# Turning softmax probabilities by transposing DMAs instead of TensorE in a cross-attention and expert kernel

## The chip, the core and the metric

One core of a Trainium2 chip runs the whole program. The metric is the device time of one execution in microseconds; the median of three runs of the kernel before is 762.41 us (762.19 to 762.47).

## What is computed

The reference is a cross-attention layer followed by a mixture of experts, both with a residual, on 16 sequences of 128 tokens with 256 features:

```
q, k, v = LN(x) WQ^T + bQ, ctx WK^T + bK, ctx WV^T + bV   # 16 heads of 64
S = q k^T / 8, masked keys replaced by -32767
x = x + softmax(S) v WO^T + bO
w, e = top 4 of 8 of softmax(LN(x) router), w normalised
x = x + sum over the 4 chosen experts of w * gelu(LN(x) up_e) down_e
```

Precision is that of float32: every large product is made of three float16 products, high by high, high by low and low by high, of operands split into a float16 high half and a float16 rest.

## The kernel before, in words

The attention works on **pairs** of sequences (i = 0 to 7) and in each on four groups of four heads (g = 0 to 3): 32 **slots** (i, g), numbered n = 4i + g. Each engine has its own function `slot(i, g)`, and the order inside it is written by hand; loops over i = 2 to 6 repeat it. A slot works on several steps at once. TensorE's slot n makes the scores of n (L539), turns the normalised result z of step n - 2 (L555), turns the probabilities of step n - 1, projects q of step n + 3, multiplies z of n - 2 by WO (`wo`), projects k of n + 3, makes P V of step n - 1 (`pv`), and projects v of n + 3. `three` (L523 to L525) issues the three partial products of each. In slot 3 the router's logits of the pair before are made ahead of `pv` from x2t, which a transposing DMA of SyncE (L437) has turned, and lists of tokens for the experts behind it; in slot 0 the next pair's normalised x is turned (L569) ahead of the v projection.

The probabilities travel so. VectorE adds the mask to the scores and finds each row's least value (`mask_scores`, L1133, one instruction a head, eight a slot). ScalarE takes the exponential (`exponentials`, L915). TensorE turns the four heads of one sequence (**image** below) into a PSUM bank in float32 (`p_transpose`, L563, twice a slot). ScalarE copies the bank into the float16 high half (`probs_high`, L924), and VectorE subtracts to get the low half (`probs_low` by `t_low`, L1116). Two PSUM banks, `trans_bank`, serve all such uses in turn (`bank_uses`, `open_t`), so a transpose waits until the use two before it has been read out. `probs` has two buffers, by the parity of g; `pt` has one.

Around this, VectorE reads out q and v (L1148, L1143), splits z (L1116, `zt_lo`), normalises the next x (`xn`, L1166), and does the routing (`route`, L1201 to L1264). ScalarE reads out k (L946) and the high half of v (L951), and scales and splits the experts' weights (`mat_scale`, `mat_high`). GpSimd takes reciprocal roots (`rstd`, L1686), low halves of the context (`ctx_low`, L1701) and of the weights (`mat_low`, L1708), the mask (`mask_penalty`, L1696), and the one-hot rows of the routed tokens (`find_rows`, 16 instructions at L394, then `find_blocks`). SyncE issues all loads and stores of this part. After slot 31 the experts begin: GpSimd gathers the rows of a tile of 256 tokens (L1794), SyncE turns them (L449), and TensorE multiplies. That part isn't touched by the change except for names of buffers.

## Time and profile before

| what | value |
|---|---|
| median of three runs | 762.41 us |
| the profiled execution | 759.76 us, of which 758.0 us are the span that the trace covers |
| TensorE (PE) busy in the span | 688.1 us, 91% |
| VectorE (DVE) busy | 451.2 us, 60% |
| ScalarE (ACT) busy | 440.4 us, 58% |
| GpSimd (POOL) busy | 334.1 us, 44% |
| chain that ended last | PE 74%, DVE 11%, ACT 6%, issue 5%, DMA 2% |

Times are microseconds from the start of the span. A row of a timeline has the start, the duration, the engine, the line and operation, the tile written and the tiles read, and in brackets how long the engine had been idle and what ended that. PE's rows are pipelined: matmuls that show 0.27 us each start 0.11 us apart. A row of a table by stretch has the stretch, its length, then for PE, PE's weight loads, DVE, ACT and POOL the busy time and the number of instructions, then TensorE's granted clock as a share of full speed, the mean share of the DMA engines and GB/s. A row of waits has the waiting engine and tile, what it waited for, and total us, times and longest. A row of groups has the number of instructions, their busy time in us and mean in ns, and the idle time ahead of them.

### The profile page before, as it was taken

What the parts mean: (1) busy time and instruction counts of PE and PEld (TensorE: products, weight loads), DVE (VectorE), ACT (ScalarE), POOL (GpSimd) and SP (SyncE); (2) the same over time, 40 slices, a digit from 0 to 9 for tenths busy, and PEclk for the clock granted to TensorE, in tenths of its full rate; (3) what the DMA queues carried; (4) which work ended last, traced back from release to release, by engine and by line L of the source; (5) the groups of instructions that cost most, each with busy time, mean ns of one, the idle gap of its engine ahead of it and who ended that gap; (6) DMA issues with size and microseconds to landing.
All of it is one profiled execution on the core that took longest, in us unless ns stands there. A gap on an engine that the chain in (4) does not pass through costs nothing.

```text
span 758.0 us, 21875 instructions
## 1 busy us (share of the span) xinstructions
PE 688.1 (91%) x7117; PEld 600.8 (79%) x7118; DVE 451.2 (60%) x1409; ACT 440.4 (58%) x1141; POOL 334.1 (44%) x359
## 2 busy tenths in 40 slices
PE   4889989899898989776999999999999999999995
PEld 3668878778787878665888888888888888888874
DVE  4768888888878788883568655444443333333322
ACT  4667877777777868562574555455544444444332
POOL 3103134737372928172554455345435544544422
PEclk9999999999999999998999999999999999999999
DMA  8400212131312112022765655466345533543531
GB/s 292 146 16 19 102 46 104 36 111 35 111 35 97 48 55 55 1 57 56 166 133 123 139 88 118 118 139 132 61 70 83 78 62 68 83 74 46 62 57 22
DMA packets 77718, 63.42 MB, mean 84 GB/s; under 512 B 50176, under 2 KB 72448, under 8 KB 75488
## 3 DMA queue, kind: packets, MB, share of 16 engines
q1 hardware_dynamic: 62880, 35.68, 18.4%
q0 software_dynamic: 13632, 18.62, 16.0%
q10 hardware_dynamic: 1152, 8.39, 3.2%
q8 instruction: 35, 0.57, 0.3%
q14 instruction: 19, 0.16, 0.1%
HBM read 37.77 MB, written 13.50 MB: 68 GB/s over the span
## 4 chain that ended last, share of the span: by engine, by line
PE 74%; DVE 11%; ACT 6%; issue 5%; DMA 2%; SPq 0%; DVEq 0%; POOLq 0%; POOL 0%; ACTq 0%
PE bank L523 23%; PE bank L525 22%; PE bank L524 22%; PE bank L563 3%; PE bank L539 2%; ACT probs L915 2%; DVE probs L1133 1%; DVE xn L1166 1%; ACT v_hi L951 1%; DVE zt_lo L1116 1%; PE bank L555 1%; ACT e_w L946 1%; ACT pt L924 1%; PE bank L569 1%; DVE e_w L1148 1%
## 5 line engine op out<-in xcount | busy, mean ns | idle before, releaser
L523 PE MATMUL bank<-moving,e_w 128*128 128x256 f16 (+1 forms) x880 | 234.4, 269 | 15.6 <-issue 5.7
L525 PE MATMUL bank<-moving,e_w 128*128 128x256 f16 (+1 forms) x880 | 234.5, 268 | 0.0
L524 PE MATMUL bank<-moving,e_w 128*128 128x256 f16 (+1 forms) x880 | 233.9, 268 | 0.0
L1494 DVE TENSOR_TENSOR pt<-probs 128x512 f16<-128x512 f32 (+1 forms) x156 | 100.5, 644 | 216.1 <-ACT probs L1063 216.1
L1062 ACT ACTIVATE probs<-bank 128x512 f16<-128x512 f32 (+1 forms) x156 | 87.2, 559 | 212.2 <-PE bank L525 211.2
L1805 POOL DMA_INDIRECT out<-y_rows,place_id x71 | 114.7, 1616 | 182.8 <-DVE y_rows L1503 151.5
L523 PE MATMUL bank<-e_w,probs 128*128 x568 | 155.0, 273 | 0.0
L524 PE MATMUL bank<-e_w,probs 128*128 x568 | 155.0, 273 | 0.0
L525 PE MATMUL bank<-e_w,pt 128*128 x568 | 154.8, 273 | 0.0
L523 PEld LDWEIGHTS bank<-moving,e_w 128*128 (+1 forms) x880 | 86.6, 98 | 31.9 <-issue 20.3
L915 ACT ACTIVATE probs<-probs,low 128x128 f32<-128x128 f32 x256 | 99.2, 391 | 7.3 <-DVE low L1133 7.3
L525 PEld LDWEIGHTS bank<-moving,e_w 128*128 (+1 forms) x880 | 86.7, 98 | 11.1 <-issue 0.3
L524 PEld LDWEIGHTS bank<-moving,e_w 128*128 (+1 forms) x880 | 86.8, 99 | 9.2
L1063 ACT ACTIVATE probs<-bank 128x512 f32<-128x512 f32 (+1 forms) x156 | 86.4, 554 | 0.0
L1794 POOL DMA_INDIRECT rows_in<-normed,place_id x71 | 73.6, 1037 | 26.1 <-issue 23.6
L524 PEld LDWEIGHTS bank<-e_w,probs 128*128 128x128 f16 x568 | 55.5, 98 | 7.9
L523 PEld LDWEIGHTS bank<-e_w,probs 128*128 128x128 f16 x568 | 55.5, 98 | 7.6 <-issue 0.2
L1686 POOL TENSOR_SCALAR ve<-mv 128x2 f32<-128x2 f32 x16 | 3.9, 243 | 130.7 <-DVE mv L1161 129.9
L924 ACT ACTIVATE pt<-bank 128x512 f16<-128x512 f32 x64 | 37.7, 589 | 39.5 <-PE bank L563 39.5
L525 PEld LDWEIGHTS bank<-e_w,pt 128*128 128x128 f16 x568 | 55.6, 98 | 5.8
L1133 DVE CUSTOM_DVE_ANT_0 probs<-bank,penalty 128x128 f32<-128x128 f32 x256 | 58.4, 284 | 1.4 <-PE bank L539 1.2
L394 POOL TENSOR_SCALAR e_w<-row_number,slot_float 128x128 f16<-128x128 f16 x96 | 57.7, 622 | 1.1 <-POOL slot_float L390 1.1
(218 smaller groups left out, 1320.2 us busy)
## 6 DMA issues: line engine op xcount, KB each, us to landing
stage<-in_expert_w SPq DMA_DIRECT2D x8, 1024.0 KB, 4.9
stage<-in_expert_w ACTq DMA_DIRECT2D x8, 1024.0 KB, 7.4
e_w<-in_attn_w SPq DMA_DIRECT2D x3, 768.0 KB, 8.1
rows_in<-in_x SPq DMA_DIRECT2D x8, 256.0 KB, 4.6
rows_in<-in_ctx_t SPq DMA_DIRECT2D x8, 256.0 KB, 2.7
x_res<-in_x SPq DMA_DIRECT2D x8, 256.0 KB, 2.9
out<-x SPq DMA_DIRECT2D x8, 256.0 KB, 2.2
normed<-x2h SPq DMA_DIRECT2D x8, 256.0 KB, 2.3
```

The costliest lines, as they stand in the source:

```text
L394: found = engine.tensor_scalar(in_row[:, n, :], row_number[:, :], slot_row[:, n:n + 1], None, ALU.is_equal)
L523: pe.matmul(dst, left_hi, right_hi, start=first, stop=False, skip_group_check=check)
L524: pe.matmul(dst, left_hi, right_lo, start=False, stop=False, skip_group_check=check)
L525: return pe.matmul(dst, left_lo, right_hi, start=False, stop=last, skip_group_check=check)
L915: act.activation(probs[:, par, b, j, :], probs[:, par, b, j, :], ACT.Exp, bias=low[:, par, n:n + 1], scale=-1.0, accum_out=total[:, par, n ...
L924: act.activation(pt_hi[:, b, :, :].rearrange("p a b -> p (a b)"), trans_bank[t_bank(i, g, f"p{b}")][:, :], ACT.Copy).then_inc(t_hi_done, 1)
L1062: act.activation(act_hi[:, q, :, 0:width], flat, ACT.Gelu_apprx_tanh, scale=1.0 / W_SCALE).then_inc(gelu_hi_done, 1)
L1063: act.activation(act_f[:, q % 2, :, 0:width], flat, ACT.Gelu_apprx_tanh, scale=1.0 / W_SCALE).then_inc(gelu_done, 1)
L1133: dve.tensor_tensor_reduce(out=probs[:, par, b, j, :], in0=src, in1=penalty[:, b, :], scale=1.0, scalar=MASKED, op0=ALU.add, op1=ALU.min, ...
L1494: dve.tensor_tensor(act_lo[:, q, :, 0:width], act_f[:, q % 2, :, 0:width], act_hi[:, q, :, 0:width], ALU.subtract).then_inc(act_ready, 1)
L1794: pool.indirect_dma_start(out=gathered[:, t % 2, sub, :], out_offset=None, in_=normed[0:tokens(t), :], in_offset=bass.IndirectOffsetOnAxis ...
L1805: pool.indirect_dma_start(out=out_flat[0:tokens(t), :], out_offset=bass.IndirectOffsetOnAxis(ap=place_id[:, places(t) + sub:places(t) + su ...
```

## The change

P is no longer turned on TensorE. ScalarE copies the exponentials from SBUF into the float16 high half as they lie, GpSimd subtracts for the low half, and SyncE turns high and low halves of an image together by one transposing DMA (eight blocks of 128x128 float16) into the operand of P V. `probs` now has one buffer and so do the halves; the turned operand has two, one of them in a place of `e_w` that the experts' weights need only later. `mask_scores` waits for GpSimd's low half of the step before (`p_split`), ScalarE's copy for the transposing DMA of the step before (`p_turned`), the DMA for the P V two steps back. The uses p0 and p1 of the PSUM banks are gone. GpSimd's `find_rows` is cut into four pieces between its new subtracts; the loads and stores of SyncE, once a row at the start of each pair, are spread over its slots.

```diff
 x2 = sb("x2", [P, 2, D], F32)
-probs = sb("probs", [P, 2, 2, GH, SEQ], F32)
-pt = sb("pt", [P, 2, 2, GH, SEQ], F16)
-pt_hi, pt_lo = pt[:, 0, :, :, :], pt[:, 1, :, :, :]
+probs_area = sb("probs_area", [P, 2, 2 * GH * SEQ], F32)
+probs = probs_area[:, 0, :].rearrange("p (b h k) -> p b h k", b=2, h=GH)
+halves = probs_area[:, 1, :].bitcast(F16).rearrange("p (b s h k) -> p b s h k", b=2, s=2, h=GH)
+pt_even = sb("pt_even", [P, 2 * 2 * GH * SEQ], F16)
+pt = [flat.rearrange("p (b s h q) -> p b s h q", b=2, s=2, h=GH)
+      for flat in (pt_even[:, :], e_w[:, SHARED - 1, 0, :])]
...
-    def trip(i):
-        if real_pair(i, 2):
+    def turn_probs(i, g):
...
+        n = HG * i + g
+        for b in range(2):
+            sp.wait_ge(p_split, 2 * n + b + 1)
+            apart(sp)
+            if not isinstance(n, int) or n >= 1:
+                sp.wait_ge(p_turned[b], 16 * n)
+                apart(sp)
+            if not isinstance(n, int) or n >= 2:
+                sp.wait_ge(pv_done, 2 * (n - 2) + b + 1)
+                apart(sp)
+            sp.dma_start_transpose(pt[g % 2][:, b, :, :, :].rearrange("p s h q -> p (s h) q"),
+                                   halves[:, b, :, :, :].rearrange("p s h k -> p (s h k)")).then_inc(p_turned[b], 16)
...
+    def slot(i, g):
+        if g == 0 and real_pair(i, 1) and not (isinstance(i, int) and i == 0):
+            sp.wait_ge(penalty_ready, i + 1)
+            apart(sp)
+            sp.dma_start(mask_in[:, :, :], two(mask_rows, i + 1)).then_inc(mask_loaded, 16)
+        if g == 1 and real_pair(i, 2):
+            sp.wait_ge(ctx_ready, i + 2)
+            apart(sp)
+            sp.dma_start(ctxt[:, :, :], ctx_rows[:, :, bass.ds((i + 2) * TOK, TOK)]).then_inc(ctx_loaded, 16)
+        if g == 1 and real_pair(i, -1) and (not isinstance(i, int) or i + 1 <= EARLY):
+            load_mat(i + 1)
+        turn_probs(i, g)
+        if g == 0 and real_pair(i, 2):
...
             sp.dma_start(x_in[:, :, :], two(x_rows, i + 2)).then_inc(x_loaded, 16)
-            sp.wait_ge(ctx_ready, i + 2)
-            apart(sp)
-            sp.dma_start(ctxt[:, :, :], ctx_rows[:, :, bass.ds((i + 2) * TOK, TOK)]).then_inc(ctx_loaded, 16)
-        if real_pair(i, -1):
+        if g == 1 and real_pair(i, -1):
...
             sp.dma_start(x_res[:, :, :], two(x_rows, i)).then_inc(res_loaded, 16)
+        if g == 2 and real_pair(i, -1):
             halves_out(i)
-        if real_pair(i, 2):
-            sp.wait_ge(penalty_ready, i + 2)
-            apart(sp)
-            sp.dma_start(mask_in[:, :, :], two(mask_rows, i + 2)).then_inc(mask_loaded, 16)
-        if not isinstance(i, int) or i + 2 <= EARLY:
-            load_mat(i + 2)
...
                                     z[:, b, 2 * j:2 * j + 2, :].rearrange("p a d -> p (a d)"), ident[:, :])
-        last.then_inc(t_full, 1)
...
-    def p_transpose(i, g, b):
-        dst = open_t(i, g, f"p{b}")
-        pe.wait_ge(exp_done, 8 * (HG * i + g - 1) + 4 * b + 4)
-        for j in range(GH):
-            last = pe.transpose(dst[:, j * SEQ:(j + 1) * SEQ], probs[:, (g - 1) % 2, b, j, :], ident[:, :])
...
         for b in range(2):
-            pe.wait_ge(t_lo_done, t_use(i, g, f"p{b}") + 1)
+            pe.wait_ge(p_turned[b], 16 * (HG * i + g))
+            part = pt[(g - 1) % 2]
...
                 v = slice(h * DK, (h + 1) * DK)
-                last = three(z_bank[:, (GH * b + j) * DK:(GH * b + j + 1) * DK], pt_hi[:, b, j, :],
-                             pt_lo[:, b, j, :], v_hi[:, b, v], v_lo[:, b, v], True, True)
+                last = three(z_bank[:, (GH * b + j) * DK:(GH * b + j + 1) * DK], part[:, b, 0, j, :],
+                             part[:, b, 1, j, :], v_hi[:, b, v], v_lo[:, b, v], True, True)
...
             z_transpose(i, g)
-        if real(i, g - 1):
-            p_transpose(i, g, 0)
...
-        if real(i, g - 1) and not real(i, g + 3):
-            p_transpose(i, g, 1)
...
             wo(i, g)
-        if real(i, g - 1) and real(i, g + 3):
-            p_transpose(i, g, 1)
...
             act.wait_ge(scored, 8 * (HG * i + g) + n + 1)
-            act.activation(probs[:, par, b, j, :], probs[:, par, b, j, :], ACT.Exp,
+            act.activation(probs[:, b, j, :], probs[:, b, j, :], ACT.Exp,
...
-        if not isinstance(i, int) or HG * i + g - 1 >= 1:
-            act.wait_ge(pv_done, 2 * (HG * i + g - 2) + b + 1)
-        act.wait_ge(t_full, t_use(i, g, f"p{b}") + 1)
-        act.activation(pt_hi[:, b, :, :].rearrange("p a b -> p (a b)"), trans_bank[t_bank(i, g, f"p{b}")][:, :],
-                       ACT.Copy).then_inc(t_hi_done, 1)
+        n = HG * i + g
+        if not isinstance(n, int) or n >= 1:
+            act.wait_ge(p_turned[b], 16 * n)
+        act.wait_ge(exp_done, 8 * n + 4 * b + 4)
+        act.activation(halves[:, b, 0, :, :], probs[:, b, :, :], ACT.Copy).then_inc(p_hi_done, 1)
...
         late = g == 0 and "ranks" in bank_uses(i, g)
-        if real(i, g) and not late:
-            exponentials(i, g, 0, range(0, GH // 2))
-        if real(i, g - 1):
-            probs_high(i, g, 0)
         if real(i, g):
-            exponentials(i, g, 0, range(0 if late else GH // 2, GH))
-        if real(i, g - 1) and late:
-            probs_high(i, g, 1)
-        if made(i) and late:
-            mat_scale(i, g, 1)
-            mat_high(i, g, 1)
+            exponentials(i, g, 0)
...
             keys_read_out(HG * i + g + 3, (g + 3) % HG)
-        if real(i, g - 1) and not late:
-            probs_high(i, g, 1)
...
             exponentials(i, g, 1, range(0, GH // 2))
+            probs_high(i, g, 0)
...
             t_high(i, g, "xn", xnt_hi[:, :, :].rearrange("p c (b t) -> p c b t", b=2))
+        if real(i, g + 3) and not late:
+            keys_read_out(HG * i + g + 3, (g + 3) % HG)
+        if real(i, g):
+            probs_high(i, g, 1)
...
             x2_high(i)
-        if real(i, g + 3) and not late:
-            keys_read_out(HG * i + g + 3, (g + 3) % HG)
-        if made(i) and not late:
+        if made(i):
...
             dve.wait_ge(scores_full, HG * i + g + 1)
-            if not isinstance(i, int) or HG * i + g >= 2:
...
-                dve.wait_ge(t_full, t_use(*((i, g - 1) if g else (i - 1, HG - 1)), "p1") + 1)
...
                 dve.wait_ge(penalty_ready, i + 1)
+            apart(dve)
+        if not isinstance(i, int) or HG * i + g >= 1:
+            dve.wait_ge(p_split, 2 * (HG * i + g) + b - 1)
...
             src = score_bank[j % 2][:, (2 * b + j // 2) * SEQ:(2 * b + j // 2 + 1) * SEQ]
-            dve.tensor_tensor_reduce(out=probs[:, par, b, j, :], in0=src, in1=penalty[:, b, :],
+            dve.tensor_tensor_reduce(out=probs[:, b, j, :], in0=src, in1=penalty[:, b, :],
...
             mask_scores(i, g, 1)
-        if real(i, g - 1) and places:
-            probs_low(i, g, 1)
...
             proj_read_out(*ahead, 0)
-        if real(i, g - 1) and not places:
-            probs_low(i, g, 0)
-            probs_low(i, g, 1)
...
+    def probs_low(i, g, b):
...
+        pool.wait_ge(p_hi_done, 2 * (HG * i + g) + b + 1)
+        apart(pool)
+        pool.tensor_tensor(halves[:, b, 1, :, :], probs[:, b, :, :], halves[:, b, 0, :, :],
+                           ALU.subtract).then_inc(p_split, 1)
...
             mat_low(i - 1, 2, 2)
+        lists = real_pair(i, -2) and real_pair(i, 0)
+        if g == 1 and lists:
+            if not isinstance(i, int) or i >= 3:
+                pool.wait_ge(t_full, t_use(i - 1, 3, "list") + 1)
+            find_rows(pool, i - 2, 0, 4)
+        if g == 2 and lists:
+            find_rows(pool, i - 2, 8, 4)
+        if g == 3 and lists:
+            find_blocks(pool, i - 2)
+        probs_low(i, g, 0)
+        if g == 1 and lists:
+            find_rows(pool, i - 2, 4, 4)
+        if g == 2 and lists:
+            find_rows(pool, i - 2, 12, 4)
...
             mask_penalty(i + 1)
+        probs_low(i, g, 1)
+        if g == 1 and real_pair(i, -1):
+            rstd(mv2, ve2, rs2, mv2_done, ve2_done, rs2_done, i - 1)
...
             ctx_low(i + 1)
-        if g == 1 and real_pair(i, -1):
-            rstd(mv2, ve2, rs2, mv2_done, ve2_done, rs2_done, i - 1)
-        if g == 1 and real_pair(i, -2) and real_pair(i, 0):
-            if not isinstance(i, int) or i >= 3:
-                pool.wait_ge(t_full, t_use(i - 1, 3, "list") + 1)
-            find_rows(pool, i - 2)
-            find_blocks(pool, i - 2)
```

How the order moves. GpSimd in slots 1 and 2 of a middle pair, before (`find_rows` is the row of 16; the wait in front of `ve` is for the statistics of x2):

```order
L1686 TENSOR_SCALAR ve<-mv 128x2
L1688 TENSOR_TENSOR rs<-ve,half 128x2
L1740 ISA
L388 ISA
L390 CAST slot_float<-slot_parts 128x32
L394 TENSOR_SCALAR e_w<-row_number,slot_float 128x128 x16
L401 TENSOR_TENSOR block_gap<-slot_float,block_start 128x256
```

and now:

```order
L393 CAST slot_float<-slot_parts 128x32
L397 TENSOR_SCALAR e_w<-row_number,slot_float 128x128 x4
L1712 ISA
L1714 TENSOR_TENSOR probs_area<-probs_area 128x512
L397 TENSOR_SCALAR e_w<-row_number,slot_float 128x128 x4
L1712 REGISTER_ALU
L1714 TENSOR_TENSOR probs_area<-probs_area 128x512
L1671 ISA
L1673 TENSOR_SCALAR ve<-mv 128x2
L1675 TENSOR_TENSOR rs<-ve,half 128x2
L397 TENSOR_SCALAR e_w<-row_number,slot_float 128x128 x4
L1712 ISA
```

Each subtract of P (L1714) stands behind a piece of `find_rows`, and the reciprocal root behind the second subtract.

SyncE from slot 2 to the end of a middle pair's loop, before:

```order
L437 DMA_TRANSPOSE x2t<-x2h 128x8x128
L439 ISA
L439 DMA normed<-x2h 128x2x512
L467 ISA
L467 DMA mask_in<-in_mask 128x2x128
```

and now:

```order
L467 DMA_TRANSPOSE pt_even<-probs_area 128x8x128
L459 REGISTER_ALU
L467 DMA_TRANSPOSE pt_even<-probs_area 128x8x128
L440 DMA_TRANSPOSE x2t<-x2h 128x8x128
L442 ISA
L442 DMA normed<-x2h 128x2x512
```

The transpose of x2 stands behind both transposes of P of slot 2.

## Rows read from the trace of the kernel before

**Rows 1.** Busy time of each engine in three stretches of the span.
```profile
75.98:84.59 8.61, 8.61 (x102) 7.55 (x101) 6.76 (x26) 7.82 (x27) 1.16 (x1) 1.00 0.41 154
102.16:303.03 200.87, 182.18 (x2186) 160.77 (x2185) 169.75 (x644) 151.66 (x501) 106.17 (x150) 0.99 0.21 66
303.03:317.23 14.20, 10.81 (x112) 9.10 (x110) 11.15 (x40) 6.99 (x25) 3.86 (x2) 0.88 0.01 2
```

**Rows 2.** The same for the four slots g = 0, 1, 2, 3 of a middle pair.
```profile
222.55:234.73 12.18, 9.47 (x112) 8.40 (x110) 10.85 (x40) 8.20 (x27) 4.78 (x4) 1.00 0.14 32
194.49:204.36 9.87, 8.66 (x103) 7.54 (x100) 8.62 (x34) 6.99 (x25) 1.17 (x1) 1.00 0.36 137
204.36:213.03 8.67, 8.67 (x102) 7.55 (x101) 7.86 (x31) 6.91 (x25) 6.83 (x13) 1.00 0.20 60
213.03:222.55 9.52, 9.37 (x130) 8.40 (x129) 6.83 (x28) 8.18 (x28) 8.80 (x14) 1.00 0.22 55
```

**Rows 3.** What TensorE waited for in the five middle pairs, 102.2 to 303 us.
```profile
PE bank L569 <- DVE xn L1166: 6.5, 5, 2.0
PE bank L563 <- DVE collected L1270: 6.4, 4, 1.6
PE bank L523 <- DVE zt_lo L1116: 5.3, 7, 1.2
```

**Rows 4.** Timeline of TensorE: the four P transposes of one image and what follows.
```profile
209.18 0.60 PE L563 MATMUL bank<-ident,probs 128*128 128x128 f32 x4
209.61 0.27 PE L523 MATMUL bank<-moving,e_w 128*128 128x256 f16 x1
```

**Rows 5.** Groups of instructions by line, 60 to 290 us.
```profile
L915 ACT ACTIVATE probs<-probs,low 128x128 f32<-128x128 f32 x188 | 72.9, 392 | 5.6 <-DVE low L1133 5.6
...
L394 POOL TENSOR_SCALAR e_w<-row_number,slot_float 128x128 f16<-128x128 f16 x68 | 40.8, 621 | 0.9 <-POOL slot_float L390 0.9
...
L1116 DVE TENSOR_TENSOR pt<-bank,pt 128x512 f16<-128x512 f32 x47 | 32.2, 687 | 13.1 <-ACT pt L924 13.1
L924 ACT ACTIVATE pt<-bank 128x512 f16<-128x512 f32 x47 | 27.7, 590 | 29.4 <-PE bank L563 29.4
...
L1701 POOL TENSOR_TENSOR moving<-rows_in,moving 128x512 f16<-128x512 f32 x6 | 7.0, 1165 | 23.5 <-ACT moving L960 23.5
...
L968 ACT ACTIVATE x2h<-y_bias 128x512 f16<-128x512 f32 x5 | 3.1, 627 | 0.6 <-DVE y_bias L1166 0.2
```

**Rows 6.** The transposing DMA of line 437, issue and landing.
```profile
L437 SPq DMA_TRANSPOSE x2t<-x2h x8: 1243/1244/1342, 93.6 to 370.1; - x8
...
DMA to landing us min/median/max: 3.1/3.1/3.9
```

**Rows 7.** Timeline of GpSimd and VectorE, the same VectorE instruction twice.
```profile
222.14 2.14 POOL L1708 TENSOR_TENSOR e_w<-stage,e_w  x1
223.49 0.93 DVE L1217 SCALAR_TENSOR_TENSOR tied<-lead,tie 128x128 f32<-128x128 f32 x1
...
340.84 0.29 DVE L1217 SCALAR_TENSOR_TENSOR tied<-lead,tie 128x128 f32<-128x128 f32 x1
```

**Rows 8.** Timeline of VectorE in slot 0 of a middle pair.
```profile
228.67 0.25 DVE L1161 BATCH_NORM_AGGREGATE mv<-bn 128x2 f32<-128x6 f32 x2
...
231.47 1.20 DVE L1166 TENSOR_SCALAR xn<-rows_in,mv,rs 128x256 f32<-128x256 f32 x2
...
237.85 0.28 DVE L1133 CUSTOM_DVE_ANT_0 probs<-bank,penalty 128x128 f32<-128x128 f32 x1
```

**Rows 9.** Timeline of GpSimd from slot (7, 1) to the first gather.
```profile
326.29 0.24 POOL L1686 TENSOR_SCALAR ve<-mv 128x2 f32<-128x2 f32 x1 [19.40 <-DVE mv L1161]
...
341.99 1.24 POOL L1794 DMA_INDIRECT rows_in<-normed,place_id  x1 [0.42 <-issue]
```

**Rows 10.** Timeline of the second slot of all: TensorE and VectorE.
```profile
41.09 0.68 DVE L1148 SCALAR_TENSOR_TENSOR e_w<-bank,bq_neg 128x512 f32<-128x512 f32 x1
...
42.51 0.19 PE L523 MATMUL bank<-v_hi,pt 128*128 128x64 f16 x1 [3.25 <-DVE pt L1116]
```

More of the change, by code:

```diff
@@ L93, in bank_uses @@
         uses.append("z")
-    if real(i, group - 1):
-        uses += ["p0", "p1"]
     if group == 3 and real_pair(i, -1):
@@ L333, in xattn_ffn @@
         exp_done = sem("exp_done")
+        p_hi_done, p_split = sem("p_hi_done"), sem("p_split")
+        p_turned = [sem(f"p_turned{b}") for b in range(2)]
         inv_done = sem("inv_done")
@@ L1014, in slot @@
                     act.activation(weight[:, :, :], shifted[:, :, :], ACT.Exp, scale=1.0 / W_SCALE).then_inc(gates_exped, 1)
-                if made(i) and not late:
+                if made(i):
                     mat_high(i, g, 1)
@@ L1079, in _ @@
             z_high(0)
-            for b in range(2):
-                probs_high(PAIRS, 0, b)
             gelu(0, 0)
```

29 lines of the change are left out of this document (12 added, 17 removed).

## The prediction

> **What bounds the kernel now.** I read the table by stretch first, then TensorE's waits, then timelines of one pair. The five middle pairs take 200.87 us, of which TensorE is busy 182.18 [rows 1]. Slot by slot [rows 2]: slot 2 is TensorE alone (8.67 us busy in 8.67), as is slot (1, 1) (8.61 in 8.61 [rows 1]); slot 3 nearly (9.37 in 9.52); slots 0 and 1 are not (9.47 in 12.18, 8.66 in 9.87), and there VectorE is the busiest (10.85 and 8.62). The waits agree: of TensorE's idle time in the middle pairs, 6.5 us go to xn, 6.4 to the transposes of P waiting for a bank that VectorE reads out late, 5.3 to zt_lo [rows 3]. So TensorE's time counts whole in slots 2 and 3 and in the early pairs, while in slots 0 and 1 a chain through VectorE sets the pace. The experts' half is untouched and stays as it is.
>
> **What goes.** Four transposes of an image take TensorE 0.43 us (next work starts 0.43 behind them [rows 4]); two images make 0.87 a slot, 31 slots outside the very first. VectorE loses two subtracts, which show 0.687 us each [rows 5] and take 0.61 from start to start, 1.2 a slot. ScalarE keeps both copies, now from SBUF: 0.627 instead of 0.590, by its copies of each kind [rows 5]; 0.07 us a slot, hidden while ScalarE is busy only 6.91 us in slot 2's 8.67 [rows 2].
>
> **What comes, and where it lies.** GpSimd gets two subtracts of 128x512 a slot, 1.165 us each by its own subtract of that shape [rows 5]. Its sum in a pair was 21.6 us of 40.2 [rows 2]; now 30.9, the closest it has been. SyncE gets two transposing DMAs a slot: the one of the same shape that is there takes 1.24 us to issue and lands 3.1 us after its start, 3.9 at worst [rows 6]. Does P arrive in time? Count from the start of slot 2's scores. Masks start at 1.2, eight exponentials cost ScalarE about 0.385 each (0.392 shown [rows 5]) and start behind z's copy at 2.3. The first image's high half is ready at 5.1 and the second's at 7.2. GpSimd has eight rows of `find_rows` in this slot, 0.62 each [rows 5], 2.5 us for each four, so the low halves end at about 6.3 and 9.9, and the DMAs land at 9.4 and 13.0. The next slot starts at 7.8 and reaches P V 5.5 later, its second image at 5.9, that is 13.7. It fits, with 0.7 to spare: P V waits nowhere if a landing stays below some 3.8 us. Behind it in SyncE's queue stands x2's transpose, issued at 11.2, landed at 14.3; the logits want it at 13.3. Before, it was early. That is about 1.0 us lost a pair in slot 3, a wait made by the queue, and nothing behind covers it.
>
> **One pair, slot by slot.** Slot 2: 8.67 - 0.87, 7.8. Slot 3: 9.52 - 0.87 + 1.0, 9.65, or 9.1 if part of the stall falls in what was idle. Slot 0 runs at VectorE's pace, which has a toll: while GpSimd subtracts, a VectorE instruction with two SBUF operands stands still. L1217 takes 0.93 us when GpSimd's 2.14 us subtract is running and 0.29 when not [rows 7]. GpSimd's subtract of the weights now comes behind P's second one and ends about 0.7 later, so L1217 waits 0.7 more; VectorE gains 0.6 by its first subtract gone. From there the stretch from the statistics (ends 228.92) to the end of xn (232.67) is 3.75 us [rows 8]. It would shrink by the second subtract and a wait, but xn itself, a two-port instruction, meets the next weight subtract, which follows the reciprocal root directly: root 1.0, subtract 2.1, rest of xn 0.5, again 3.6. Slot 0: 12.05. Slot 1: from xn's end to the first mask is 5.2 us [rows 8], all of it VectorE, and TensorE waits for the zt_lo behind it. It loses only the 0.43 of transposes behind that wait, so 9.4. But P's second subtract now lies among the routing steps with two SBUF operands and can hold one for up to 1.2. I take half: 10.0. The sum is 39.4 to 39.5 against 40.24; I take a gain of **0.9** a pair. Bounds: 1.9 if no routing step is held and the x2 stall is half covered; nothing if all are held.
>
> The Trainium skill (GPSIMD Engine Reference, section 8, Key points) says that GpSimd shares its SBUF interfaces with VectorE and contends with instructions in a two-port mode or with two SBUF inputs. The trace agrees (0.93 against 0.29), and it speaks against this change: without the rule the middle pairs would gain what the third case below gives, with it only the figure above.
>
> **The sum.** Early: in slot (0, 1) TensorE stood 3.25 us for P's low half, until 42.51; now it goes on once q is read out (41.09 plus 0.6 [rows 10]), and v follows P V at 41.7 in place of 43.8: 2.1. The six PE-bound slots (0, 2) to (1, 3): 6 x 0.87 = 5.2, less one x2 stall of 0.9. Together 6.4. Middle: 5 x 0.9 = 4.5. Slot (7, 0) lasts 14.20 us at a clock of 0.88 [rows 1], since transposes of P wait for the late bank and the clock drops; with them gone q is projected at once and WO's wait is what is left: 1.2. From slot (7, 1), which starts at 317.23 [rows 1], to the first gather, 341.99 [rows 9], GpSimd is the chain before and stays it: it waits until the root at 326.29 [rows 9], 9.1 us, and then does sixteen rows, blocks and gather without a pause. Now the rows start some 1.5 into the slot, but six subtracts, 7.0 us, stand among them: 8.5 in place of 9.1, gain 0.6. The gather, its turning and the experts are as they were. Total 6.4 + 4.5 + 1.2 + 0.6 = **12.7 us**. The profiled execution goes from 759.76 to 747.1, its span from 758.0 to 745.3; the median runs 2.65 us above the profiled one, so 762.41 - 12.7 = 749.7.
>
> **The rivals.**
> A. *The forecast*, TensorE's relief kept where it was the bound, mostly lost in slots 0 and 1: 744 to 756. Chance 0.45.
> B. *TensorE's relief comes through.* xn isn't held, the routing steps aren't either, slots 0 and 1 give 1.8 and 0.5: 2.5 a pair instead of 0.9, so 8 us more: 741, with parts of the end better too 737. For it: VectorE loses 1.2 us a slot in the very slots where it is the bound. Against it: the collisions of rows 7 and 8 need only the order of GpSimd's queue, which the change keeps in slot 0. Chance 0.19.
> C. *GpSimd and the one buffer take the middle.* With 30.9 us of work in 39, and each mask waiting for GpSimd's subtract of the step before, GpSimd's waits (for the statistics, for ScalarE's copy) begin to hold masks. If that adds 1.9 a pair to my sum, the middle loses 1.0 a pair: 759. If also the early slots, where GpSimd is nearly idle (1.16 us in (1, 1) [rows 1]), gain less: 762. Chance 0.20, a third of it over the old time.
> D. *Slower: the turned P comes late.* Two transposes of P and one of x2 go through one queue among loads of 1 MB; 3.1 is the landing of a lone one. The spare is 0.7, so this decides from 3.8 us on. At 5.5 us each of the 16 slots that TensorE bounds (six early, slots 2 and 3 of five pairs) loses 1.7, 27 us, and gains 12.7: 777; at 4.8, 766. Against it: the worst of the eight is 3.9, and a load of 1 MB goes out in slot 1 only. Chance 0.16, four fifths of it over the old time.
> That the transposes remain in some form is excluded: the order shows none of them on TensorE.
>
> The Trainium skill (VectorE: DVE Perf Modes, section The three transpose paths) gives 1309 ns for a 128x128 block by the DMA's crossbar against 390 on TensorE. Taken block after block, an estimate by that page is 10.5 us for the eight blocks, 21 a slot, and case D in the extreme, over 1100 us for the kernel. The row has 3.1 us for eight, so its blocks don't follow each other at that rate, and the sum goes by the row.
>
> **How the numbers follow.** The predicted time is A's, 749.7. The range takes in A and C, most of B and D's near half: 740 to 766, which leaves out some 0.17. About 0.2% (1.5 us) is what a measurement of this kernel can tell from no change, so faster means below 760.9. Faster: 0.45 + 0.19 + 0.08 of C + 0.01 of D = 0.73. Same: 0.05 of C and 0.02 of D, 0.07. Slower: 0.07 of C and 0.13 of D, 0.20.
>
> **What would show it.** Slots like (1, 1) at 7.8 us instead of 8.61 with TensorE busy throughout: the relief is real. Pairs of 39.4 us; TensorE waiting some 1 us for x2t in slot 3, xn and zt_lo its other waits, and L1217 above 1 us. No wait of P V for its DMA, landings of 3.1 to 3.9. GpSimd 410 us busy. I am wrong if P V waits for landings (D), if masks wait for GpSimd's subtract (C), or if pairs come below 38.3 (B).

## The result, and the profile after

The changed kernel takes 766.38 us (median of 5; 765.45 to 772.07) against 762.19 of the kernel before beside it (761.71 to 762.47): ratio 1.0073, 95% interval 1.004 to 1.0106. The ratio is one of means and goes by seven executions of the changed kernel (770.31 and 766.53 besides the five), which is why it is more than the 1.0055 of the medians. By the medians the kernel is slower by 4.2 us where 12.7 less were forecast. The profiled execution is the longest of them all (772.07, span 770.1): it is 5.7 us over the median, and where in it these lie is not known.

The same stretches as [rows 1, 2], in the changed kernel: the five middle pairs, then slots 0 to 3 of pair 5. Columns: start:end and length, busy time of PE, PEld, DVE, ACT and POOL, granted TensorE clock, DMA share, GB/s.

```profile
104.02:313.75 209.73, 173.23 (x2026) 146.91 (x2026) 165.99 (x605) 152.79 (x501) 156.93 (x192) 0.95 0.51 114
229.55:243.90 14.35, 10.27 (x105) 8.53 (x102) 12.28 (x40) 7.76 (x27) 6.50 (x6) 0.84 0.22 46
243.90:253.09 9.19, 8.85 (x96) 7.64 (x93) 8.39 (x29) 7.69 (x26) 7.26 (x11) 0.87 0.63 171
253.09:260.99 7.90, 7.79 (x94) 6.67 (x93) 5.89 (x27) 7.21 (x25) 7.82 (x12) 1.00 0.75 166
260.99:271.36 10.37, 8.66 (x121) 7.43 (x120) 6.44 (x26) 7.85 (x26) 9.81 (x13) 1.00 0.61 126
```

TensorE did lose its work: it is busy 173.23 us in the middle pairs instead of 182.18, and slot 2 takes 7.90 instead of 8.67. But the middle pairs are 8.9 us longer. In this pair the loss lies in slot 0, 14.35 instead of 12.18 us, and 0.9 in slot 3; pairs 2 and 6 have it for the most part in slot 1, 12.05 instead of 9.3 and 9.9. TensorE's waits in that stretch (total, times, longest) say for what, to be read against [rows 3]:

```profile
PE bank L548 <- DVE zt_lo L1116: 15.0, 15, 2.6
PE bank L587 <- DVE xn L1166: 14.8, 5, 3.0
PE bank L548 <- DMA x2t<-x2h: 6.2, 5, 1.5
```

The wait for `collected` is gone with the P transposes; xn costs 8.3 us more, zt_lo 9.7, and x2t is new. The timelines of GpSimd and VectorE around xn in slot (5, 0) show where the first of these comes from:

```profile
235.70 0.22 POOL L1673 TENSOR_SCALAR ve<-mv 128x2 f32<-128x2 f32 x1 [4.18 <-DVE mv L1161]
236.00 0.72 POOL L1675 TENSOR_TENSOR rs<-ve,half 128x2 f32<-128x2 f32 x1
236.69 2.12 POOL L1695 TENSOR_TENSOR e_w<-stage,e_w  x1
238.82 1.15 POOL L1714 TENSOR_TENSOR probs_area<-probs_area 128x512 f16<-128x512 f32 x1
...
236.91 3.22 DVE L1166 TENSOR_SCALAR xn<-rows_in,mv,rs 128x256 f32<-128x256 f32 x2
```

The two instructions of xn took 1.20 us before [rows 8]. Now the first stands until GpSimd's matrix subtract (L1695, 2.12 us) ends at 238.81, and the second until P's first low half (L1714), which follows without a gap, ends at 239.97. VectorE's relief is there too: xn starts 7.36 us into the slot, before it was 8.92. The hold takes 2.0 us and the relief gives 1.6, so xn ends only 0.5 us later in the slot than before. TensorE, which now arrives sooner, stands 2.95 us, and the clock of the slot falls to 0.84, part of it at the lower of its two levels: the v projection's matmuls behind the wait start 0.21 us apart instead of 0.11. From the end of xn to the end of the slot it takes 3.8 us instead of 2.1, and that is the other 1.7 us of slot 0's 2.2.

### The profile page after: what moved, and what is told of

It is laid out like the page before. It is cut to its first block, busy times and chain, and to the rows that moved or that the text cites. A ratio compares the mean times of both kernels' runs of the same rounds, so it can differ in the third digit from the quotient of the medians.

```text
span 770.1 us, 21688 instructions
## 1 busy us (share of the span) xinstructions
PE 676.1 (88%) x6861; PEld 580.6 (75%) x6862; DVE 437.7 (57%) x1345; ACT 442.9 (58%) x1141; POOL 410.3 (53%) x423
## 4 chain that ended last, share of the span: by engine, by line
PE 62%; DVE 12%; issue 9%; POOL 6%; ACT 5%; DMA 5%; SPq 1%; DVEq 0%; POOLq 0%; ACTq 0%
PE bank L548 20%; PE bank L550 19%; PE bank L549 19%; POOL e_w L397 3%; DVE probs_area L1133 2%; POOL probs_area L1714 2%; DMA x2t<-x2h 2%; ACT probs_area L925 2%; DVE xn L1166 1%; PE bank L564 1%; PE bank L587 1%; DVE tied L1217 1%; ACT v_hi L961 1%; DMA e_w<-probs_area 1%; DVE zt_lo L1116 1%
## 5 line engine op out<-in xcount | busy, mean ns | idle before, releaser
L1483 DVE TENSOR_TENSOR pt_even<-probs_area 128x512 f16<-128x512 f32 (+1 forms) x156 | 100.4, 643 | 216.1 <-ACT probs_area L1065 216.0
L1064 ACT ACTIVATE probs_area<-bank 128x512 f16<-128x512 f32 (+1 forms) x156 | 87.2, 559 | 213.3 <-PE bank L550 213.3
L549 PE MATMUL bank<-e_w,probs_area 128*128 x568 | 155.1, 273 | 0.0
L548 PE MATMUL bank<-e_w,probs_area 128*128 x568 | 155.0, 273 | 0.0
L550 PE MATMUL bank<-e_w,pt_even 128*128 x568 | 154.8, 273 | 0.0
L1714 POOL TENSOR_TENSOR probs_area<-probs_area 128x512 f16<-128x512 f32 x64 | 74.2, 1160 | 76.9 <-ACT probs_area L935 76.0
L925 ACT ACTIVATE probs_area<-probs_area,low 128x128 f32<-128x128 f32 x256 | 99.0, 390 | 22.6 <-DVE low L1133 22.5
L1065 ACT ACTIVATE probs_area<-bank 128x512 f32<-128x512 f32 (+1 forms) x156 | 86.5, 554 | 0.0
L549 PEld LDWEIGHTS bank<-e_w,probs_area 128*128 128x128 f16 x568 | 55.5, 98 | 8.3 <-issue 0.5
L548 PEld LDWEIGHTS bank<-e_w,probs_area 128*128 128x128 f16 x568 | 55.5, 98 | 7.6 <-issue 0.2
L550 PEld LDWEIGHTS bank<-e_w,pt_even 128*128 128x128 f16 x568 | 55.6, 98 | 5.8
L1133 DVE CUSTOM_DVE_ANT_0 probs_area<-bank,penalty 128x128 f32<-128x128 f32 x256 | 58.4, 283 | 2.5 <-PE bank L564 2.3
```

The lines of the kernel that those rows point to most:

```text
L548: pe.matmul(dst, left_hi, right_hi, start=first, stop=False, skip_group_check=check)
L549: pe.matmul(dst, left_hi, right_lo, start=False, stop=False, skip_group_check=check)
L550: return pe.matmul(dst, left_lo, right_hi, start=False, stop=last, skip_group_check=check)
L925: act.activation(probs[:, b, j, :], probs[:, b, j, :], ACT.Exp, bias=low[:, par, n:n + 1], scale=-1.0, accum_out=total[:, par, n:n + 1]).t ...
L1064: act.activation(act_hi[:, q, :, 0:width], flat, ACT.Gelu_apprx_tanh, scale=1.0 / W_SCALE).then_inc(gelu_hi_done, 1)
L1065: act.activation(act_f[:, q % 2, :, 0:width], flat, ACT.Gelu_apprx_tanh, scale=1.0 / W_SCALE).then_inc(gelu_done, 1)
```

## Experiments

Each run was timed beside the kernel before; the times are medians, and the ratio, of means, is to the kernel before, with its 95% interval. Lengths of slots are of the profiled execution.

**1. GpSimd's matrix subtract between P's two low halves.** In GpSimd's slot 0:

```diff
-                if g == 0 and real_pair(i, -1) and real_pair(i, 0):
-                    mat_low(i - 1, 2, 2)
 ...
                 probs_low(i, g, 0)
+                if g == 0 and real_pair(i, -1) and real_pair(i, 0):
+                    mat_low(i - 1, 2, 2)
```

> The changed kernel with one step of GpSimd in slot 0 put elsewhere: the subtract of the expert matrix's second half (2.12 us) runs between P's two subtracts instead of ahead of the first, in a stretch in which GpSimd is idle for 3.6 us. Theory 1 (the two instructions of xn stand while a subtract of GpSimd runs): xn starts free at about +7.4 us of slot 0 and takes 0.7 to 1.3 us instead of 3.2, TensorE's wait for it falls from 2.95 to about 1.1 us in each of six slots, 11 us in all: about 755. Theory 2 on top (the half clock behind that wait goes with it, 1.3 us of v projection, 0.4 of transposes, up to 1 of scores): up to 20 us, 746 to 750. Rival (xn is late for its statistics and its place on VectorE, GpSimd's subtract does not touch it): xn still takes over 2 us, 764 to 768.

762.96 us, 1.0005 (0.9993 to 1.0017). xn is free (0.73 us) and slot 0 of pair 5 takes 10.13 us. But slot 1 takes 13.39, at a clock of 0.87: there the subtract meets the routing steps, and one that takes 0.18 us stands 2.06.

```profile
234.36 2.13 POOL L1695 TENSOR_TENSOR e_w<-stage,e_w  x1
234.46 2.06 DVE L1245 TENSOR_TENSOR values<-gate,values 128x16 f16<-128x16 f32 x1
```

The hold moved with the subtract. The time fell by 3.4 us, not by the 11 to 20 of the two theories, and lies outside the rival's range too: the mechanism stands, its price was too high, since slot 1 took most of it back.

**2. x2's transposing DMA between the two P transposes** of slot 2 in SyncE's queue (`halves_out` split, its transpose issued ahead of b = 1).

> The changed kernel with x2's transposing DMA issued between the two P transposes of slot 2 instead of behind both. Theory 3 (x2 turned comes late because SyncE issues it behind P): the wait for x2t goes (6.2 us at five places, and one more pair outside that stretch), 5 to 8 us in all: 758 to 761, unless P's second half, now behind it in the queue, comes late to P V. Rival (the place after it ends later anyway, by VectorE and GpSimd in slot 0): the 6 us of waits go and return at zt_lo or xn of the next slot, 765 to 767.

767.08 us, 1.0054 (1.0034 to 1.0073): nothing gained. The wait for x2t is gone and slot 3 takes 8.66 us, yet slot (5, 0) takes 15.18: zt_lo is waited for 2.05 us at its start. Slot 3's end comes sooner, and with it the place where VectorE's L1225 (L1220 in the changed kernel) stands 2.10 us under the matrix subtract that closes GpSimd's slot 3. The rival was right (its range ended at 767).

**3. The kernel before, with a longer subtract**: one of the two quarters of the matrix that `mat_low(i - 1, 2, 2)` subtracts is done once more ahead of it on GpSimd.

```diff
...
+                    pool.tensor_tensor(mat_part(i - 1, 1, 2, 1), mat_staged(i - 1, 2, 1), mat_part(i - 1, 0, 2, 1),
+                                       ALU.subtract).then_inc(twice, 1)
+                    pool.wait_ge(twice, i)
                     mat_low(i - 1, 2, 2)
```

> The kernel before, with a quarter of the expert matrix's subtract in slot 0 done twice on GpSimd (about 1.1 us more, in front of the subtract itself; the values are the same). GpSimd is idle for 3.7 us behind it. Theory 1 (hold): xn, which starts 0.7 us before that subtract ends, now stands 1.1 us more, and TensorE's wait of 1.3 us becomes 2.4: 6 slots, plus 6 to 8 us, and if the half clock comes with it up to plus 15: 769 to 777. Rival (no hold, GpSimd has room): 762 to 763.

770.50 us, 1.0104 (1.0083 to 1.0124): 8.0 us more, out of 1.16 us of GpSimd's idle time in front of the xn of six slots. A longer stretch of subtracts at this place is enough for a loss, without the change:

```profile
237.79 1.16 POOL L1730 TENSOR_TENSOR e_w<-stage,e_w  x1
239.13 2.12 POOL L1709 TENSOR_TENSOR e_w<-stage,e_w  x1 [0.18 <-POOL e_w L1730]
...
239.19 2.52 DVE L1167 TENSOR_SCALAR xn<-rows_in,mv,rs 128x256 f32<-128x256 f32 x2
```

Slot (5, 0) goes from 12.18 to 13.48 us, as much as xn is held longer (2.52 instead of 1.20), with TensorE's clock at 1.00.

**4. Filler matmuls ahead of the wait for xn**, 24 of 128x256, to keep TensorE's clock up.

> The changed kernel with 24 matmuls of 128x256 whose results nobody reads, on TensorE in front of its wait for xn in slot 0 (2.6 us of work at 0.107 us each in a wait of 2.95 us; the transposes overwrite their bank). Theory 2 (the halved clock behind the wait is itself a large part of the loss): the granted clock of the middle slots 0 and 1 goes from 0.84 to 0.88 back to 0.97 or more, the 12 matmuls of the v projection are spaced 0.11 instead of 0.21 us, the scores take 1.2 instead of 2.1 us: 2 to 2.8 us a slot, 12 to 17 us in all: 749 to 754. Rival (the time is in the wait alone, the slower matmuls are covered by VectorE's lateness in slot 1): 764 to 768.

768.59 us, 1.0072 (1.0046 to 1.0097): no gain, and 0.6 us above even the rival's range. The clock is back at 1.00 and slot (5, 0) takes 12.61 us, 1.7 less; slot (5, 1) takes 10.38, 1.2 more, since it waits 2.59 us for zt_lo. The rows are these two slots, and slot (6, 1) of the changed kernel without fillers:

```profile
228.95:241.56 12.61, 11.17 (x128) 9.68 (x126) 11.81 (x38) 6.60 (x24) 6.14 (x5) 1.00 0.21 42
241.56:251.94 10.38, 7.79 (x95) 6.67 (x92) 9.48 (x34) 8.79 (x28) 7.75 (x11) 1.00 0.60 151
```
```profile
283.98:296.03 12.05, 9.46 (x95) 7.57 (x93) 9.35 (x34) 8.78 (x28) 9.22 (x13) 0.86 0.53 138
```

The theory of the clock fell as it was put, 12 to 17 us: most of what the lower level costs in slot 0, VectorE's chain gives back in slot 1. The two slots together take 22.99 instead of 23.54 us. But the lower level isn't free. The pairs 3 to 5 of the changed kernel have it behind the wait for xn (slot 0 14.06 to 14.35, slot 1 9.2 to 9.4) and lie 0.3 to 0.5 us over the 22.99; pairs 2 and 6 (slot 0 12.84 and 12.62, slot 1 12.05) have it behind a wait of 2.6 us for zt_lo, where nothing covers it: from there to slot 2 TensorE takes 6.40 us, and 4.73 in run 4, so their sums are 24.9 and 24.7. The executions point the same way: the two of the changed kernel with a mean clock of 0.966 took 770.3 and 772.1 us, the five with 0.970 to 0.972 took 765.5 to 766.9. That the medians of this run and of the changed kernel still agree was not followed further.

**5. P's low halves on VectorE** (0.69 us each), the rest as changed.

> The changed kernel with P's low halves subtracted by VectorE (about 0.69 us each, as its x2 subtract of the same shape) instead of GpSimd (1.16 us); the transposing DMAs stay, TensorE has no P transposes. Theory 1 (GpSimd's 64 subtracts hold VectorE, themselves and by pushing the matrix subtract into xn): with GpSimd back to its old load, xn takes 1.2 us as before, TensorE's wait for it is 1 to 1.5 us, slot 0 takes 12.0 to 12.5 instead of 14.1 us: 750 to 757. Rival (turning P by DMA and giving up the P transposes does not pay of itself, since VectorE's order in slots 0 and 1 sets their length): no better than the changed kernel, 763 to 768, VectorE busy 480 us again.

756.33 us, 0.991 (0.9881 to 0.9939): 10 us under the changed kernel and 6.3 under the one before, within the expected range. Slot (5, 0) takes 11.52 us. xn does not take the 1.2 expected but 2.38: VectorE reaches it 0.22 us after the start of the matrix subtract (223.49 and 223.27), where it was 1.4 us after it in the kernel before. Only P's part of the hold is gone, and L1214 and L1217 take 0.28 each instead of 0.97 and 1.17.

**6. The matrix subtract at the head of slot 0 on GpSimd**, and, in two further runs, this with the edit of run 2, and with that and P's low halves on VectorE.

> The changed kernel with the expert matrix's second subtract (2.12 us) at the head of slot 0 on GpSimd, ahead of the rstd of x, in a stretch in which GpSimd waits 4.2 us for mv and VectorE reads mostly PSUM. Theory 1 in the form that the first experiment left (the hold falls on whatever SBUF-to-SBUF instruction VectorE has under the subtract, so where it lies decides): xn is free (0.73 to 1.2 us, wait 0.5 us) and, other than there, slot 1 stays at 9.2 to 9.9 us instead of 13.6; slot 0 is 10.1 to 10.6; pairs of 37.5 to 38.5 against 41.9: 738 to 748. Rival (slot 1 is late of itself once slot 0 is short, since z, the routing steps and v_lo take VectorE as long as before): slot 1 again over 13 us and 760 to 764.

> The same with x2's transposing DMA between the two P transposes as well. Theory 3 with theory 1: slot 3 is 8.7 instead of 9.9 us and nothing after it takes that back, 4 to 7 us under the run with the matrix subtract alone. Rival (slot 3 only meets VectorE's and GpSimd's last steps sooner: the 1.2 us come back as a wait for zt_lo in slot 0, as they did before): within 1 us of that run.

> P's low halves on VectorE, the matrix subtract at the head of slot 0 and x2's transpose between P's. If GpSimd's subtracts of P still cost by themselves where they now lie (the routing steps of slots 0 and 3), this is under the same kernel with them on GpSimd by 2 to 6 us: 734 to 745. If VectorE's own busy time now sets slots 0 and 1, it is above it by 2 to 8 us: 745 to 755.

771.12 us, 1.0121 (1.0102 to 1.014); 775.01, 1.0154 (1.0116 to 1.0192); 772.00, 1.0129 (1.0088 to 1.017). All three missed, on the slow side. xn is free, but the two matrix subtracts now follow one another, and the last steps that pick the experts, on which zt_lo waits in VectorE's order, stand under them:

```profile
230.70 2.10 DVE L1220 SCALAR_TENSOR_TENSOR lead<-lead,tied 128x128 f32<-128x128 f32 x1
```

It takes 0.29 when it is free. "GpSimd is idle there" was the wrong test; what VectorE runs at the time is the right one.

**7. The matrix subtract gated**: ahead of the root, but only once VectorE has passed those steps. On GpSimd, in three kernels: with P's low halves on VectorE, in the changed kernel, and in the kernel before.

```diff
+                if g == 0 and real_pair(i, -1) and real_pair(i, 0):
+                    if not isinstance(i, int) or i >= 2:
+                        pool.wait_ge(routing, ROUTE_STEPS * (i - 2) + (ROUTE_PICKED - 1))
+                    mat_low(i - 1, 2, 2)
                 if "xn" in bank_uses(i, g):
                     rstd(mv1, ve1, rs1, mv1_done, ve1_done, rs1_done, i + 1)
-                if g == 0 and real_pair(i, -1) and real_pair(i, 0):
-                    mat_low(i - 1, 2, 2)
```

> The changed kernel, low halves on GpSimd, with the same gated place for the matrix subtract. It parts the two kinds of hold: what is left of the loss is P's own subtracts. If only the pushed matrix subtract matters: xn at 0.73 us, slot 0 at 10 to 10.8, slot 1 at 9.2 to 9.9: 744 to 750. If P's own subtracts hold the routing steps between slots 0 and 1 (1.1 us each on L1260 and L1264, as the two runs with a short slot 0 showed): slot 1 at 12.5 to 13.5, 757 to 764.

> The kernel before with the same gated place for the matrix subtract, to tell how much of a gain belongs to this step alone. xn there takes 1.20 us of which 0.47 are held, in six slots: 2 to 4 us off, 758.5 to 760.5. Rival (TensorE's wait of 1.3 us is otherwise covered, nothing gained, or the gate makes it late): 762 to 764.

> P's low halves on VectorE, and GpSimd's second matrix subtract (2.13 us) ahead of the rstd of x but only after VectorE's last routing step of the pair (picked), so that over it VectorE evicts PSUM, masks and takes statistics. Hold theory (a GpSimd tensor subtract stands VectorE's SBUF-to-SBUF steps of two inputs or per-partition scalars, and only those): xn 0.73 instead of 2.38 us, the steps L1217 to L1226 free, slot 0 some 10.0 to 10.8 instead of 11.5 us, and of the 1.6 us some may come back in slot 1: 743 to 751, at or under 756.3 less 5. Rival (any VectorE step stands, PSUM readers too): zt_lo 2 us later, slot 0 13 us as in the ungated order: 765 to 772.

The changed kernel: 754.98 us, 0.989 (0.9869 to 0.9912), 11.4 less than without the gate, between the two cases set out. The kernel before: 756.87, 0.9917 (0.9897 to 0.9938), 6.0 less and so more than the 2 to 4 expected, since beside slot 0 of the middle pairs (11.70 for 12.18) the slots (2, 0) and (7, 0) are 2.0 and 2.1 us shorter. With P's low halves on VectorE: 762.30, 0.9983 (0.9953 to 1.0013), from 755.8 to 767.5 in its twelve runs.

GpSimd's timeline and VectorE's, from the gated changed kernel, slot (5, 0):

```profile
223.40 2.13 POOL L1695 TENSOR_TENSOR e_w<-stage,e_w  x1 [1.51 <-DVE picked L1226]
...
223.36 0.69 DVE L1116 TENSOR_TENSOR zt_lo<-bank,zt_hi 128x512 f16<-128x512 f32 x1
223.96 0.28 DVE L1133 CUSTOM_DVE_ANT_0 probs_area<-bank,penalty 128x128 f32<-128x128 f32 x1
...
224.80 0.75 DVE L1154 BATCH_NORM_STATS2 bn<-rows_in 128x6 f32<-128x256 f32 x2
...
227.28 0.73 DVE L1166 TENSOR_SCALAR xn<-rows_in,mv,rs 128x256 f32<-128x256 f32 x2
```

Over the same subtract, instructions with an operand in PSUM (L1116, L1133) and the statistics run at their full pace: the hold is one of certain instructions, not of the engine. Nor is it one of everything that reads and writes SBUF alone. In slot (2, 0) of run 3, under one matrix subtract, a reduce and a reciprocal pass and a step with two SBUF inputs stands (free, it takes 0.17):

```profile
116.45 2.28 POOL L1709 TENSOR_TENSOR e_w<-stage,e_w  x1 [0.18 <-POOL e_w L1730]
116.67 0.16 DVE L1234 TENSOR_REDUCE mass<-chosen 128x2 f32<-128x16 f32 x1
116.75 0.19 DVE L1281 RECIPROCAL inv<-total 128x8 f32<-128x8 f32 x1
...
117.65 1.12 DVE L1238 SCALAR_TENSOR_TENSOR gate<-chosen,inv_mass 128x16 f32<-128x16 f32 x1
```

What is left of P's own holds in the gated changed kernel stands a little later, and slot (5, 1) takes 12.22 us:

```profile
231.25 1.10 DVE L1260 TENSOR_SCALAR slot_parts<-slot_of 128x16 int32<-128x16 int32 x1
232.39 0.17 DVE L1262 TENSOR_SCALAR slot_parts<-slot_of 128x16 int32<-128x16 int32 x1
232.60 1.20 DVE L1264 TENSOR_TENSOR picked_sum<-picked_sum,picked 128x8 f16<-128x8 f16 x2
...
231.17 1.16 POOL L1714 TENSOR_TENSOR probs_area<-probs_area 128x512 f16<-128x512 f32 x1 [0.81 <-ACT probs_area L935]
232.62 1.16 POOL L1688 TENSOR_TENSOR moving<-rows_in,moving 128x512 f16<-128x512 f32 x1 [0.29 <-ACT moving L970]
```

The third kernel is a miss, 11 us above the theory's range and 2.7 below the rival's. Its profiled execution is the longest of the twelve (767.54). In it slot 0 came as expected (9.83 us, xn 0.73), but slot 1 took 14.15 at a clock of 0.76: VectorE stands idle for 1.07 us ahead of P's first low half, until ScalarE's high half is there, and L1264 takes 1.20 for its two instructions instead of 0.36. TensorE waits 3.33 us for zt_lo, and from there to slot 2 it takes 7.43 us, in run 5 4.73. The clock goes with the time in all twelve: the three shortest (755.8 to 757.2) have a mean of 0.967 to 0.973, the five longest 0.946 to 0.959. Why its times scatter so, and lie 6 us over run 5 at the median, was not settled.

**8. On top of the gate.** Three edits of the changed kernel (24 fillers ahead of the wait for zt_lo in slot 1; zt_lo ahead of the first masks in VectorE's slot 1; both with run 2's edit), and the second of them in the kernel before.

```diff
                     if g == 1 and real_pair(i, -1):
+                        for _ in range(24):
+                            pe.matmul(z_bank[:, 0:256], w_hi[:, 0, 0:P], w_hi[:, 0, 0:256], start=True, stop=True)
...
+                first = g == 1 and real_pair(i, -1)
-                if real(i, g) and not places:
+                if real(i, g) and not places and not first:
                     mask_scores(i, g, 0)
...
```

> The changed kernel with the gated matrix subtract, and 24 matmuls of 128x256 that nobody reads (2.6 us at 0.107) on TensorE ahead of its wait for zt_lo in slot 1 (2.8 us there, granted clock of that slot 0.86). If the half clock behind the wait costs time of its own: the clock of slot 1 goes to 1.00, the slot from 12.2 to 10.6 to 11.2 us, 5 to 8 us in all: 747 to 750. If what runs at the half clock is only waited for by nobody (VectorE late in any case): slot 1 stays within 0.3 us or slot 2 takes it back: 753 to 757.

> The changed kernel with the gated matrix subtract, and VectorE in slot 1 subtracts zt_lo ahead of the first four masks instead of behind them. If VectorE's order is what makes zt_lo late: it comes 0.8 us or more earlier, TensorE's wait of 2.8 us in slot 1 falls to 1.3 to 2.0, and the half clock with it: 1 to 2.5 us a pair, 743 to 750. If the lateness is handed on (ScalarE's exponentials start 0.7 us later and P with them): 753 to 757.

> The three together (zt_lo first and fillers in slot 1, x2's transpose between P's). If clock and order both count, and the wait for x2t of 1.0 to 1.5 us is not handed on: 738 to 746. If only one of them counts: 747 to 751. If none: 753 to 757.

> The kernel before with the gated matrix subtract and zt_lo first in slot 1. TensorE waits 1.2 us for zt_lo in that slot, at full clock. If VectorE's order makes it late: 0.7 to 1.2 us a pair off 756.9, 750 to 753, which is what the changed kernel in the same order has to beat. If it is handed on: 755 to 758.

Fillers: 755.58 us, 0.9897 (0.988 to 0.9914), as without. The clock is 0.99 instead of 0.97 over the middle pairs, slot (5, 1) takes 10.58 instead of 12.22 us and slot 2 does not take it back, as the theory of the clock wanted; the middle pairs are 1.8 us shorter. But the early slots and the first three of pair 7 are 2.0 longer in the profiled execution, and the time is the rival's: what the clock gives in these pairs doesn't show in the whole. zt_lo first: 753.70, 0.9888 (0.9865 to 0.991), the fastest of all, though by 1.3 us only, so handed on for the most part. All three: 760.39, 0.9969 (0.9955 to 0.9984), above all three cases and worse than any of them alone would suggest: with x2t early slot 0 starts sooner and again waits 2.93 us for zt_lo behind a held L1228 (2.10 us; the line is L1220 in the changed kernel). In the kernel before, zt_lo first gives 754.27, 0.9884 (0.9865 to 0.9903), 2.6 less than the gate alone and between the two cases set out.

So with GpSimd's matrix subtract and one VectorE step in better places, the kernels with and without the change stand at 753.7 and 754.3, and the data do not tell them apart.

The middle pairs and the slots (5, 1) and (5, 3) of that changed kernel (zt_lo first), and the middle pairs of that kernel before:

```profile
99.88:297.24 197.36, 167.98 (x2026) 143.43 (x2025) 153.91 (x604) 151.55 (x501) 156.81 (x192) 0.98 0.54 122
228.82:238.54 9.72, 7.79 (x95) 6.67 (x93) 8.96 (x33) 7.94 (x28) 6.59 (x9) 1.00 0.66 151
247.13:257.85 10.72, 8.67 (x122) 7.44 (x121) 6.47 (x26) 7.62 (x26) 10.16 (x14) 1.00 0.58 122
```
```profile
105.50:299.59 194.09, 181.69 (x2187) 159.81 (x2186) 167.09 (x644) 150.94 (x501) 106.25 (x150) 1.00 0.22 68
```

TensorE has 13.7 us less to do in the middle pairs and they still take 3.3 us more. What the changed kernel gains lies ahead of them: it starts them 5.6 us sooner. Of this 3.7 are the slots (0, 0) and (0, 1), whose length scatters (together 25.4 us here, 22.5 in the kernel before with the gate alone).

## Why the prediction was wrong

**The step that failed** is slot 0: "xn itself ... meets the next weight subtract, which follows the reciprocal root directly: root 1.0, subtract 2.1, rest of xn 0.5, again 3.6. Slot 0: 12.05". The collision was foreseen and priced for one instruction of GpSimd. Behind the weight subtract stands P's first low half, whose high half was there at 238.68, before the subtract ended at 238.81, and it holds xn's second instruction 1.15 us more. From the end of the statistics to the end of xn it is 4.6 us (235.54 to 240.13) instead of 3.6. The prediction had placed P's second subtract among the routing steps and P's first nowhere. Slot 0 measured 14.06 to 14.35 in three of the five middle pairs (12.62 and 12.84 in the others, which lose it in slot 1). Run 3 shows such a hold to be enough for a loss (8.0 us in the kernel before), run 7 that moving the subtract from it takes 11.4 us off the changed kernel.

**The clock** is the second step: the prediction has no term for it in the middle pairs, though it reads a clock of 0.88 in slot (7, 0). Behind the longer waits (2.95 us for xn, 2.59 for zt_lo) TensorE's work ran at the lower level in each of the five pairs, in three behind the first and in two behind the second; why these two kept the full clock behind the same wait for xn stays open. Slots 0 and 1 take 23.97 us on average for the 22.05 forecast; at the full clock (run 4, pair 5) they take 22.99, so about 0.9 of the 1.9 us are holds and 1.0 the clock, an estimate from these sums.

**Slot 1** was given 10.0. It takes 9.2 to 9.4 or 12.05, and is only to be read with slot 0. The two together were 22.05 before and are 23.3 to 24.9, where 22.05 was forecast: the sum goes by VectorE's chain through xn to the next zt_lo and by the clock behind the two waits, and it is the quantity that should have been forecast. The 0.6 us for a held routing step were too few: from xn's end to TensorE's going on with zt_lo it was 6.76 us before and is 7.71 at the least, with L1260 at 1.14 us under P's second low half where that falls whole (0.17 before).

**Slots 2 and 3.** Slot 2 was right (7.9 for 7.8). Slot 3 takes 9.8 to 10.4 for 9.65; the wait for x2t is 1.2 us on average for 1.0, as foreseen, but what it cost was not additive: with the wait gone (run 2) nothing came back, since slot 0 starts sooner into a held step. L1217 stands 1.17 us for "above 1 us", L1214 0.97 with it, which the prediction did not have. The prediction's own four slots add up to 39.5, a gain of 0.74 a pair and not 0.9, and its terms for slot 0 give 12.13 for 12.05: about 1 us of the 12.7 had no ground.

**The early slots** gained 1.8 us of the 6.4 from slot (0, 1) to (2, 0) (67.71 to 65.90) in the profiled execution, and 4.2 in that of the gated changed kernel. Slot (0, 1), forecast 2.1 shorter, is 0.9 shorter in the one and 2.5 in the other (12.53 and 10.98 for 13.46), though the gate does not touch it: it scatters. The six slots behind it were to give 4.3 and gave 0.9 and 1.7, so this term was more than twice too large. The relief is 0.7 in slot (1, 2) (7.96 for 8.66), and nothing or next to it in (1, 1) and (1, 3) (8.69 and 8.85 for 8.61 and 8.91), although TensorE's busy time in (1, 1) fell to the 7.80 foreseen: it now waits 0.89 and 0.76 us for zt_lo there, which it did not before. In (1, 1) VectorE begins zt_lo at 81.72, when ScalarE's high half of z, the last of a row of steps without a pause, has just ended (81.69). So with 0.87 us off TensorE these slots were no longer its own.

**The middle as a whole**: 4.5 us less forecast, 8.9 more measured, in a profiled execution that is 5.7 over its median. **The end**: slot (7, 0) 13.47 for 14.20, 0.7 of the 1.2; from (7, 1) to the first gather (354.48) 27.3 us where 24.8 were, 0.6 less forecast, another 2.5 lost. Six subtracts of P stand among the rows, as foreseen; but the first row comes 2.6 us into the slot for 1.5, and GpSimd stands 1.65 and 0.81 us until ScalarE's high halves are there. The ledger of the two profiled spans: up to slot (0, 1) +3.7, to (2, 0) -1.8, middle +8.9, slot (7, 0) -0.7, to the first gather +2.5, the rest -0.4, 12.2 for 12.1 in all. Of these the first is mostly scatter: slot (0, 1) starts at 34.5 to 36.9 us in the four profiles of the kernel before and its variants (35.8 on average), and at 36.1 to 38.1 in those of the changed one (37.0); slot (0, 0) takes about 9.0 or 10.4 to 10.7 us in both kinds.

**The rivals.** D did not occur: P V waits for no landing, although the slowest takes twice the 3.1 us.

```profile
L467 SPq DMA_TRANSPOSE pt_even<-probs_area x32: 1231/1240/1722, 35.6 to 347.5; - x32
...
DMA to landing us min/median/max: 3.0/3.1/6.4
```

The estimate of over 1100 us by the Trainium skill's per-block figure (VectorE: DVE Perf Modes, The three transpose paths) is not borne out; 64 of them land in 3.1 us at the median. C named the right engine and the wrong mechanism: no mask waits for GpSimd's subtract, and GpSimd with 410.3 us busy (410 forecast) is far from full. Its queue's order did it, with the clock behind the waits. B, the relief coming through, is what the gate was for, and even then the middle pairs take 197 to 198 us, not the 188 of B: P's own subtracts and the context's hold L1260 and L1264. The rule of the Trainium skill that was weighed (GPSIMD Engine Reference, section 8, Key points: GpSimd shares its SBUF interfaces with VectorE) bore more harshly on the case than the sum had it. The trace agrees in every placement tried: 3.22, 2.06, 2.10 and 1.10 us for steps that take 0.73, 0.18, 0.29 and 0.17.

## What to carry to other kernels

Before an elementwise step goes to GpSimd, write down which VectorE instruction will run beside each of its instructions, the queue's next one included, and add the whole remaining length of the GpSimd instruction to the first that has two inputs in SBUF, or is a tensor_scalar, copy or cast from SBUF to SBUF; put long GpSimd subtracts over VectorE's PSUM reads, statistics, reduces and reciprocals, by a semaphore if need be. Where two slots are coupled by one engine's chain, forecast their sum: time taken from one slot, by clock, by order or by an earlier DMA, came back for the most part in the next ones in the runs 1, 2 and 4 and with zt_lo first in run 8. And compare a change with the old kernel in its best order too: the step of 6 us that the experiments found was open to the kernel before.
